# SiLU evaluated by ScalarE itself, with the decays gathered in bursts, in a Mamba and mixture-of-experts block

### Which function is being tuned?

```python
u = silu(conv(in_proj(ctx)) + conv_b)
delta = softplus(dt_proj(x_dbl) + dt_b)
state = state * exp(delta * A) + (delta * u) * B_t       # 512 time steps, 16 states
y = (sum(state * C_t) + D * u) * silu(z)                 # z = layernorm(x)
x = x + tanh(g_xattn) * y
h = silu(x2 @ W1) * (x2 @ Wg)                            # x2 = layernorm(x); shared + 7 routed experts
x = x + tanh(g_ffn) * sum_e(w_e * (h_e @ W2_e))
```

### What does the change do?

ScalarE evaluates silu directly for u, z and h. VectorE's products with (tanh + 1) go, and with them the halved constants. silu and exp now lie in different function tables, so ScalarE changes tables by a small activation (`table`) at chosen places, and the decays of a routed step, formerly three after each tile, are made in a burst of four in tile 0 and a burst of eight behind tile 3. In VectorE's step `between(2j)` now stands ahead of the wait for the activation. The router's first part moves into the shared step.

```diff
+            def table(func):
+                if loads:
+                    act.wait_ge(table_in, len(loads))
+                loads.append(func)
+                act.activation(table_out[:], ones[:], func).then_inc(table_in, 1)
...
-                    act.activation(dA[0][:, et, :], u[:, et, :], ACT.Tanh, scale=0.5).then_inc(ut_done, 1)
+                    act.activation(u[:, et, :], u[:, et, :], ACT.Silu).then_inc(u_ready, 1)
...
-                    act.activation(z2[:, i, :], ps_mid[bank][:], ACT.Tanh, scale=0.5).then_inc(zt_ready, 1)
+                    act.activation(z2[:, i, :], ps_mid[bank][:], ACT.Silu).then_inc(mid_read[bank], 1)
...
-                    act.activation(h_tmp[j % 2][:], ps_h1[j % 2][:], ACT.Tanh, scale=0.5).then_inc(t_done, 1)
+                    act.activation(h_tmp[j % 2][:], ps_h1[j % 2][:], ACT.Silu).then_inc(t_done, 1)
...
                     if j == 3 and m is not None:
                         front_dt(m, 0)
                         front_init(m, 1)
+                        router_exp(b)
...
                         front_ln(m, range(T))
+                        table(ACT.Silu)
...
                 def first_routed(j):
                     if j == 0:
-                        router_exp(b)
                         front_z(m, (0, 1))
-                    if j == 1:
-                        decays(m, 0, 2)
                     if j == 2:
                         front_z(m, (2, 3))
-                        decays(m, 2, T)
                     if j == 3:
-                        decays(m, T, 2 * T)
+                        table(ACT.Exp)
+                        decays(m, 0, 2 * T)
+                        table(ACT.Silu)
+                def second(j):
+                    if j == 0:
+                        table(ACT.Exp)
+                        decays(m, ahead, ahead + T)
+                        table(ACT.Silu)
+                def third(j):
+                    if j == T - 1 and ahead + T < T * DS:
+                        table(ACT.Exp)
+                        decays(m, ahead + T, ahead + 3 * T)
+                        table(ACT.Silu)
...
                     ahead = T * (3 * (e - 2) + 2)
-                    routed_step(STEPS * b + e, lambda j: decays(m, ahead + 3 * j, ahead + 3 * (j + 1)))
+                    routed_step(STEPS * b + e, third, second)
...
                 for j in range(T):
+                    between(2 * j)
                     dve.wait_ge(t_done, T * step + j + 1)
-                    dve.scalar_tensor_tensor(out=h_tmp[j % 2][:], in0=h_tmp[j % 2][:], scalar=1.0, in1=ps_h1[j % 2][:],
-                                             op0=ALU.add, op1=ALU.mult).then_inc(m_done, 1)
-                    between(2 * j)
-                    dve.wait_ge(m_done, T * step + j + 1)
                     dve.wait_ge(hg_done, T * step + j + 1)
                     dve.tensor_tensor(h_tmp[j % 2][:], h_tmp[j % 2][:], ps_hg[:], ALU.mult).then_inc(h_made, 1)
                     between(2 * j + 1)
```

More of the change, by code:

```diff
@@ L64, in gated_block @@
         neg_A = sb("neg_A", [P, T, DS])
-        half_D = sb("half_D", [P, T])
+        D_col = sb("D_col", [P, T])
         gates = sb("gates", [P, 2])
         gate_tanh = sb("gate_tanh", [P, 2])
-        half_tgf = sb("half_tgf", [P, 1])
-        half_tgx = sb("half_tgx", [P, 1])
+        tgx, tgf = gate_tanh[:, 0:1], gate_tanh[:, 1:2]
         diag_D = sb("diag_D", [P, T, P])
@@ L116, in gated_block @@
         pause = sb("pause", [P, 1])
-        first_act = sb("first_act", [P, 1])
+        table_out = sb("table_out", [P, 1])
         rank = sb("rank", [P, T, NE])
@@ L155, in gated_block @@
         conv_done = sem("conv_done")
-        ut_done = sem("ut_done")
+        table_in = sem("table_in")
         u_ready = sem("u_ready")
@@ L170, in gated_block @@
         zn_ready = sem("zn_ready")
-        zt_ready = sem("zt_ready")
         zero_done = sem("zero_done")
@@ L189, in gated_block @@
         t_done = sem("t_done")
-        m_done = sem("m_done")
         h_made = sem("h_made")
@@ L568, in x2_to_columns @@
                         if some(m):
-                            pe.wait_ge(m_done, T * STEPS * m)
+                            pe.wait_ge(t_done, T * STEPS * m)
                     for k in range(T):
@@ L604, in up @@
                 if j >= 2:
-                    pe.wait_ge(m_done, T * step + j - 1)
+                    pe.wait_ge(t_done, T * step + j - 1)
                 product(ps_h1[j % 2], 0, j).then_inc(h1_done, 1)
@@ L700, in _ @@
             pe.wait_ge(const_ld, 16 * NCONST)
-            pe.wait_ge(setup_v, 2)
             keep_warm(WARM_CONV, ps_mid[0])
@@ L729, in _ @@
             pe.wait_ge(in_staged, T * (NB - 1))
-            pe.wait_ge(setup_v, 8)
+            pe.wait_ge(setup_v, 4)
             keep_warm(WARM_NORM, ps_y[1])
@@ L749, in _ @@
                 (dt_w[:], t["dt_wT"]),
-                (half_D[:], t["D"]),
+                (D_col[:], t["D"]),
                 (gates[:, 0:1], bcast(t["g_xattn"], 1)),
@@ L765, in front_conv, with front_silu @@
                                    scale=conv_w[:, et, DC - 1:DC]).then_inc(tap0_done, 1)
-            def front_tanh(m, tiles=range(T)):
-                if some(m):
-                    act.wait_ge(scan_done, 2 * DS * m)
+            def table(func):
[3 more added lines that the diff above has]
+                act.activation(table_out[:], ones[:], func).then_inc(table_in, 1)
+            def front_silu(m, tiles=range(T)):
                 for et in tiles:
@@ L938, in after @@
                         if some(b) and m is not None:
-                            front_tanh(m)
+                            front_silu(m)
                         router_columns(b)
@@ L960, in shared_step, with routed_step @@
                     down(STEPS * b)
-            def routed_step(step, after=None):
-                up(step, None, first_round(step + 1), after)
+            def routed_step(step, after=None, between=None):
+                up(step, between, first_round(step + 1), after)
                 if first_round(step + 1):
@@ L996, in store_out @@
                 act.dma_start(out[bass.ds(b, 1)].rearrange("a (i p) d -> p (a i) d", p=P), acc[:]).then_inc(out_st, 16)
+            loads = []
             act.dma_start(in_w[:], t["in_wT"].rearrange("(k p) e -> p k e", p=P)).then_inc(in_w_ld, 16)
@@ L1003, in _ @@
             act.wait_ge(setup_v, 1)
-            act.activation(first_act[:], ones[:], ACT.Tanh)
+            table(ACT.Silu)
             act.wait_ge(conv_ld, 16 * NCONV)
             front_conv(0, (0, 1))
-            front_tanh(0, (0,))
+            front_silu(0, (0,))
             front_conv(0, (2,))
-            front_tanh(0, (1,))
+            front_silu(0, (1,))
             front_conv(0, (3,))
@@ L1012, in _ @@
             act.activation(gate_tanh[:], gates[:], ACT.Tanh).then_inc(setup_a, 1)
+            front_silu(0, (2,))
+            stage(1, 0)
+            front_silu(0, (3,))
             act.activation(neg_A[:], neg_A[:], ACT.Exp).then_inc(setup_a, 1)
[L1014 to L1017, removed]
             for et in range(T):
-                act.activation(diag_D[:, et, :], ident[:], ACT.Copy, scale=half_D[:, et:et + 1]).then_inc(setup_a, 1)
+                act.activation(diag_D[:, et, :], ident[:], ACT.Copy, scale=D_col[:, et:et + 1]).then_inc(setup_a, 1)
             front_xd(0)
@@ L1027, in _ @@
             stage(1, 2)
-            front_z(0, (0, 1))
+            table(ACT.Silu)
+            front_z(0, range(T))
             stage(1, 3)
-            front_z(0, (2, 3))
+            table(ACT.Exp)
             decays(0, T, 2 * T)
@@ L1077, in first_conv @@
                                              op0=ALU.mult, op1=ALU.add).then_inc(conv_done, 1)
[L1079 to L1082, removed]
             def first_low(w, j):
@@ L1089, in first_low @@
                 dve.tensor_tensor(half(w, j, 1), raw, half(w, j, 0).bitcast(F32), ALU.subtract).then_inc(lo, 1)
[L1091 to L1095, removed]
             def mean_and_var(m, stat_done, var_done):
@@ L1117, in front_zn @@
                                       ALU.subtract, ALU.mult).then_inc(zn_ready, 1)
[L1119 to L1124, removed]
             def front_zero(m, odd):
@@ L1129, in front_zero @@
                     dve.wait_ge(zero_done, 2 * m + 1)
+                    dve.wait_ge(*taken(m, front_place(m, f"z{T - 1}")))
                 else:
@@ L1163, in front_du @@
                 dve.wait_ge(*taken(m, front_place(m, "xproj")))
-                dve.scalar_tensor_tensor(out=u[:], in0=delta[:], scalar=0.5, in1=u[:],
-                                         op0=ALU.mult, op1=ALU.mult).then_inc(du_ready, 1)
+                dve.tensor_tensor(u[:], delta[:], u[:], ALU.mult).then_inc(du_ready, 1)
             def bmul(m, n, h):
@@ L1203, in first_make_y @@
                 for i in range(T):
+                    dve.wait_ge(*taken(0, front_place(0, f"z{i}")))
```

(31 more changed lines are left out.)

### What does the profiler show before the change?

How to read it: one execution, slowest core, us unless ns; L and a number is a source line. 1 busy time by engine, 2 the same in 40 slices (tenths; PEclk the granted TensorE clock), 3 DMA queues, 4 the chain that set the end, 5 groups by cost and what they waited for, 6 DMA issues and landing times.

```text
span 1431.7 us, 18122 instructions
## 1 busy us (share of the span) xinstructions
PE 1374.6 (96%) x6290; PEld 1067.3 (75%) x6290; DVE 1051.2 (73%) x1271; ACT 509.9 (36%) x860; POOL 430.8 (30%) x224
## 2 busy tenths in 40 slices
PE   8888799999899999999999999999999999999999
PEld 4444577777777886877777886877777888888887
DVE  7999776898889785788889784788889753222222
ACT  5787446444443235333332135333333121111111
POOL 0000045776777511133332211133322211111111
PEclk8999999999999999999999999999999999999999
DMA  6244327665576762556655662655655555555552
GB/s 216 103 158 152 132 106 256 255 230 207 202 267 243 257 206 84 192 183 199 195 178 175 227 223 79 198 177 199 198 176 180 194 193 190 193 192 189 176 176 88
DMA packets 90797, 266.38 MB, mean 186 GB/s; under 512 B 11472, under 2 KB 11600, under 8 KB 90336
## 3 DMA queue, kind: packets, MB, share of 16 engines
q1 hardware_dynamic: 85472, 258.39, 53.1%
q10 hardware_dynamic: 5248, 6.96, 1.4%
HBM read 207.39 MB, written 57.93 MB: 185 GB/s over the span
## 4 chain that ended last, share of the span: by engine, by line
PE 68%; DVE 22%; issue 8%; ACT 1%; DMA 0%; DVEq 0%; POOL 0%; ACTq 0%
PE ps_hg L477 20%; PE ps_h L477 17%; PE ps_y L477 13%; DVE st L1183 10%; PE ps_y L636 8%; PE ps_mid L555 4%; DVE y_rows L1189 3%; DVE st L1174 3%; DVE u L1063 1%; PE ps_mid L525 1%; DVE h_tmp L1308 1%; DVE h_tmp L1313 1%; PE ps_mid L521 1%; PE ps_mid L518 1%; ACT h_tmp L906 1%
## 5 line engine op out<-in xcount | busy, mean ns | idle before, releaser
L1464 POOL TENSOR_TENSOR h_lo<-h_tmp,h_hi 128x512 fp32r<-128x512 f32 x128 | 281.3, 2197 | 749.6 <-ACT h_hi L912 708.1
L477 PE MATMUL ps_hg<-x_hi,wg_split 128*128 128x512 f32 x1024 | 350.9, 404 | 0.3 <-DVE h_tmp L1313 0.3
L477 PE MATMUL ps_h<-x_hi,w_split 128*128 128x512 f32 x1024 | 345.8, 399 | 2.0 <-DVE x_lo L1240 1.4
L1183 DVE TENSOR_TENSOR_SCAN st<-dA,st 128x1024 f32<-128x1024 f32 x128 | 296.3, 2324 | 0.0
L477 PE MATMUL ps_y<-w_split,h_hi 128*128 128x512 f32 x1024 | 256.8, 398 | 1.2 <-ACT h_hi L912 1.2
L912 ACT ACTIVATE h_hi<-h_tmp 128x512 fp32r<-128x512 f32 x128 | 80.9, 632 | 437.4 <-DVE h_tmp L1313 437.4
L477 PEld LDWEIGHTS ps_hg<-x_hi,wg_split 128*128 128x128 f32 x1024 | 196.1, 192 | 41.8 <-DVE h_tmp L1313 0.7
L477 PEld LDWEIGHTS ps_h<-x_hi,w_split 128*128 128x128 f32 x1024 | 192.3, 188 | 42.3 <-DVE x_lo L1240 1.7
L477 PEld LDWEIGHTS ps_y<-w_split,h_hi 128*128 128x128 f32 x1024 | 188.7, 189 | 40.0 <-ACT h_hi L912 2.4
L1308 DVE SCALAR_TENSOR_TENSOR h_tmp<-h_tmp,ps_h 128x512 f32<-128x512 f32 x128 | 87.8, 686 | 161.0 <-ACT h_tmp L906 160.6
L477 PE MATMUL ps_hg<-x_lo,wg_split 128*128 128x512 f32 x512 | 202.7, 396 | 0.0
(11 more groups left out here) (148 smaller groups left out, 1124.9 us busy)
## 6 DMA issues: line engine op xcount, KB each, us to landing
w_split<-split_scratch SPq DMA_DIRECT2D x192, 512.0 KB, 5.0
wg_split<-split_scratch SPq DMA_DIRECT2D x96, 512.0 KB, 4.3
split_scratch<-w_split SPq DMA_DIRECT2D x64, 512.0 KB, 3.8
b_all<-xd_scratch SPq DMA_DIRECT2D x64, 256.0 KB, 4.1
split_scratch<-wg_split SPq DMA_DIRECT2D x32, 512.0 KB, 3.0
w_raw<-in_W_dram SPq DMA_DIRECT2D x14, 1024.0 KB, 7.2
wg_raw<-in_Wg_dram SPq DMA_DIRECT2D x7, 1024.0 KB, 9.9
dA<-in_x_dram SPq DMA_DIRECT2D x4, 1024.0 KB, 7.8
```

The source lines that it names most:

```text
L477: mm = pe.matmul(out_, lhs[a], rhs[c], start=first and q == 0, stop=last and q == len(sides) - 1)
L1183: dve.tensor_tensor_scan(flat[1], flat[0], flat[1], 0.0, ALU.mult, ALU.add).then_inc(scan_done, 1)
L1464: pool.tensor_tensor(h_lo[:, j, :], h_tmp[j % 2][:], h_hi[:, j, :].bitcast(F32), ALU.subtract).then_inc(hl_ready, 1)
```

### What were the times without the change?

| what | value |
|---|---|
| median of 3 runs | 1433.49 us (1430.92 to 1434.11) |
| profiled execution's own time | 1433.47 us |
| span in its trace | 1431.7 us |
| TensorE busy | 1374.6 us, 96% |
| VectorE busy | 1051.2 us, 73% |
| ScalarE busy | 509.9 us, 36% |
| GpSimd busy | 430.8 us, 30% |
| chain that ended last | TensorE 68%, VectorE 22%, issue 8%, ScalarE 1% |

### What happened to the run time?

New time over old: 0.9839, so faster.

| | median us | range | ratio to before |
|---|---|---|---|
| before | 1432.26 | 1430.92 to 1434.11 | |
| after | 1409.05 | 1408.40 to 1409.97 | 0.9839 (95% interval 0.9827 to 0.9851) |

A forecast was written before the change was run, and what follows sets the result against it. TensorE was taken to bound most of the kernel, with batch 0's chain running through VectorE in the first half of its step. 1433.5 - 11.5 (five batch 0 steps) - 2 (front and shared steps) = 1420 us; range 1408 to 1431.

The forecast's parts named there:

- The gain of a batch 0 step: Routed steps of batch 0: 2.3 us less in each of five steps, about 11.5 us.
- a scan of point 3 that comes 1.3 to 2 us sooner: Batch 0 routed step: with two VectorE products of 0.6 us gone ahead of it, this scan starts 1.3 to 2 us earlier.
- up to 1.6 us of clock: Batch 0 routed step: up to 1.6 us more where the gate product of twelve matmuls keeps the full clock.
- VectorE's removed products buy almost nothing: Batches 1 and 2, and the last batch without scan: almost no gain, TensorE being busy 39.1 of a 40.0 us step.
- The last batch, which has no scan: Last batch: no scan at all, so VectorE's removed products buy almost nothing there.
- Sequence 0's front and the shared steps: There a VectorE product behind u goes, some 2 us gained; the z products are paid back by two table loads.
- The burst hides: Tile 0 on ScalarE: two loads and four decays, 5.4 us, mostly hidden; next activation wanted about 6.4 us after the previous starts.
- the prediction's slower kernel: Burst delays tile 0's rounding and tile 1's silu: TensorE stalls 1.5 us in fifteen scan steps, 1449 us; slower 0.09.
- The floor near 41 us: Batch 0 routed step: GpSimd with 33.5 busy us and the transposes set a floor near 41 us.

### Why was the prediction right, and where it was not?

The prediction was 1420 us in a range of 1408 to 1431; 1409.05 us were measured. The direction, the main place (batch 0) and the mechanism held; two sizes were too small. That silu on ScalarE and the gathered decays are not needed for the gain was not foreseen.

**The main cause.** In a routed step of batch 0 TensorE stops, behind tile 1, at the transposes of the scan's states (point 4 of the step) until VectorE's scan of point 3 is done, and VectorE came to tile 1's gate product, ahead of that scan, 2.4 us late. TensorE stood for 2.13 us, the granted clock then fell to 0.50 and the next twelve matmuls took 4.36 instead of 2.77 us. After the change VectorE is in time, the stall is 1.36 us, the clock stays at 1.00, and the step takes 41.03 instead of 44.60 us. Five such steps are 16.5 of the 25 us between the traces. Moving VectorE's scan work ahead of its wait for the activation, and nothing else, takes the step to 41.05 us as well.

**The gain of a batch 0 step was put at 2.3 us; it was 3.3 us on average over five.** The terms were named rightly: a scan of point 3 that comes 1.3 to 2 us sooner, and up to 1.6 us of clock. In four of the five steps that scan started 2.3 us sooner and ended 1.4 us sooner, as it took 0.9 us longer, and the clock gave back 1.5 to 1.6 us in every step. The mis-sized term of the sum was the clock's: behind a scan 1.3 to 2 us sooner, 2.3 us leave only 0.3 to 1.0 us for it. Shorter waits up to the next such transposes (point 8), which the prediction had not named, gave another 0.6 us, so the three middle steps gained 1.4 + 1.6 + 0.6 us. The first step gained 3.6 us, although its scan came only 0.6 us sooner, and the last one 2.25 us. Together that is 16.5 us for five steps instead of 11.5.

**"VectorE's removed products buy almost nothing" in batches 1 and 2.** Their step fell from 40.0 to 39.3 us, 2.9 us in each batch, 5.9 together. TensorE was busy 39.1 of 40.0 us before. Most of the 0.9 us of idle was waits for scans: 0.57 us at point 4, which stayed, and 0.27 us at point 8 (the next transposes that wait for a scan), which went. With the wait went 0.4 us of TensorE's busy time. A TensorE share of 98% was read as no room at all. The last batch, which has no scan, stayed the same within 0.1 us (268.6 us), as predicted. About 1 us was lost in batch 1's shared step (51.65 to 52.63 us), where the granted clock was 0.50 for some 3 us in the trace after the change and never in the one before; in the other kernels tried this step took 51.0 to 52.7 us, so it is not put down to the change.

**Sequence 0's front and the shared steps were put at 2 us.** The front gave 1.4 us and batch 0's shared step 0.5; batch 1's shared step took 1.0 back. A further 1.1 us came from batch 0's first routed step, which the prediction had not named. That loads in the front cost time, against what the z products save, agrees with the kernel that leaves out silu and with it the loads: it came to its first expert step 2.8 us sooner.

**The burst hides.** The prediction gave 5.4 us to two loads and four decays of ScalarE in tile 0 and said that this should mostly hide; they took 5.5 us. With the loads left out the steps were the same, 41.0 and 39.3 us. But this holds because of the new order of VectorE: with the old order in the kernel after, TensorE's stall was 2.6 instead of 1.36 us in four of the five steps, and two of them took 42.7 and 43.0 us. That is the way by which the prediction's slower kernel would have come about.

**The floor near 41 us** came out at 41.05, and by these traces GpSimd does set it, though by the timing of single operations and not by its 34.6 busy us, and the chain of waits does not name it. In five kernels (after the change; with the product put back; without loads; and the kernel before with the product left out or with the order alone) the scan of point 3 started 14.0 to 14.6 us into the step and ended at 17.1 to 17.2 us in all of them, in the last four of the five steps. What they share is a GpSimd subtraction that ends at 15.0 us, 2.15 us ahead of the scan's end. So VectorE half a microsecond sooner bought nothing more. No run took GpSimd's work away, so how far the step would fall without it is not shown.

**The parts don't add up.** Alone in the kernel before, leaving out the product of h brought 24.5 us, moving VectorE's scan work ahead of its wait for the activation 21 us, and gathering the decays 15 us; all together 23 us. The first two shorten the same wait to 1.36 us. The gathering leaves that wait at 2.1 us and takes away what followed it: the wait at point 8, and the slow clock in three of five steps. With the product put back into the kernel after, it took 1410.1 us. So silu on ScalarE is not itself what made this kernel faster: tanh with one moved line comes to 1412.9 us (ratio 0.9834 to 0.9867, against 0.9827 to 0.9851 for the whole change), and the intervals overlap. What is left between them, if anything, are the 1.4 us of the front and 1.1 us of the first routed step.

### What carries over to other kernels?

When one engine's wait ends with another engine's work, ask how late that other engine takes up the last input it needs: here 2.4 us, and moving independent work ahead of a wait repaired it as well as removing work did. Before removing work, try the order. Price a stall of TensorE with its clock: 2.1 us of standing cost up to 1.6 us more afterwards, so a gain that just avoids it is about twice what the waits alone show. And where VectorE and GpSimd work side by side, look at which GpSimd operation runs when a VectorE operation starts: here it decided when the scan ended, and half a microsecond of VectorE's readiness did not.

### What did the runs show of the hardware?

- The clock behind a stall is not settled by its length alone. In the kernel with only the decays gathered, TensorE stood 2.15 us and the gate product took 2.78 us in one step, and it stood 2.13 us and the product took 4.34 us in the next. In the kernel after with the old order of VectorE, it stood 2.6 us four times, and the gate product behind took 2.8 us in two of the four. Over the five steps of batch 0 with a whole scan load, in all eight kernels, the clock fell behind 9 of 14 stalls of 2.1 to 2.6 us and behind none of 26 stalls of 1.0 to 1.9 us (the stalls at point 4).
- A change of function table cost ScalarE 1.28 us, and the next activation started 0.02 us behind it (at 387.80 us, behind a load from 386.50 to 387.78, which itself began 0.02 us behind the activation ahead of it). The Trainium skill, "ScalarE: Activation LUTs", section "What ACT_TABLE_LOAD costs", gives 1283 ns for the load, which the trace shows too, but another 1380 ns of drain with every switch; these traces don't show that part, and the measurement decides. The decays between two loads start 1.4 us after the first begins.
- A scan of VectorE that starts while a GpSimd subtraction runs ends 2.15 us behind the end of that subtraction. In the same five steps, over all eight kernels, 119 scans started so, and all ended 2.14 to 2.15 us behind it; the other 113 scans, of the same shape, took 2.27 to 2.28 us each. So the scan of point 1 before the change took 3.38 us (a subtraction ran 1.23 us into it), and that of point 3 after it 3.15 us. The mean of a scan in a batch 0 step is 2.83 us after the change against 2.28 us in batch 1, where GpSimd is busy 11 us of 39 instead of 35 of 41. GpSimd's operations vary in turn, from 1.3 to 3.3 us for equal shapes. GpSimd in a batch 0 step after the change, in order of time, with equal shapes:

```profile
396.04 1.30 POOL L1450 TENSOR_TENSOR wg_split<-wg_raw,wg_split 128x512 fp32r<-128x512 f32 x1
397.29 3.27 POOL L1439 TENSOR_TENSOR w_split<-w_raw,w_split 128x512 fp32r<-128x512 f32 x1
```

The Trainium skill, "SBUF — State Buffer", section "SBUF: two separate sides", says that the port pair both engines share is an exclusive lock, which a VectorE operation with two inputs in SBUF contests with a GpSimd one that reads SBUF. By that rule the longer scan waits for the subtraction and then runs at its usual speed. The 119 scans agree, with their fixed 2.15 us, though no run here took GpSimd's work away. It is why 0.9 of the 2.3 us by which the scan of point 3 started sooner were lost again (3.15 us of scan against 2.27 in the kernel before).
